# Two attentions of a hybrid block: reordering their last slots, and moving a layer norm into the FFN units

## The edit

The layer norm of a chunk gets its own tables of slots. For chunk 2 at the first attention, statistics and GpSimd's part go from slots 33 and 34 to 35, scaling from 35 to 36, transposes from 36 to 37, the low half from 37 to 38. At the second, scaling goes from slot 35 to 40, transposes and halves from 36 to 41, the low half from 37 to 42. ScalarE's load of the Silu table goes from slot 32 to 35 in the first attention, and one is added in slot 35 of the second. From slot 34 of the second attention TensorE issues both pairs of second scores one after the other, then the maxima, the routing weights and the value products, and only then output transposes and side steps. VectorE makes the last copy of the routing weights (CB) and the last but one of the output (OTS) there in place of ScalarE.

```diff
@@ -331,6 +331,11 @@
 
             return TP if k or c == CHUNKS - 1 else MT
 
+        NORM_STATS = [{17: 0, 25: 1, 35: 2, 41: 3}, {18: 0, 26: 1, 34: 2, 42: 3}]
+        NORM_POOL = [{18: 0, 26: 1, 35: 2, 42: 3}, {18: 0, 26: 1, 34: 2, 42: 3}]
+        NORM_SCALE = [{19: 0, 27: 1, 36: 2, 43: 3}, {19: 0, 27: 1, 40: 2, 43: 3}]
+        NORM_TURN = [{20: 0, 28: 1, 37: 2, 44: 3}, {20: 0, 28: 1, 41: 2, 44: 3}]
+        NORM_LOW = [{21: 0, 29: 1, 38: 2, 45: 3}, {21: 0, 29: 1, 42: 2, 45: 3}]
         FIRST_SLOT = [0, 2]
         PROJECTION_SLOT = {2: 0, 4: 1}
         FEATURE_SLOT = {0: (0, 0)}
@@ -725,11 +730,12 @@
                         pool.wait_ge(s_bc, 16 * 4)
                     pool.tensor_tensor(tiles(c), tiles(c), BO[:, k, :].unsqueeze(1).broadcast_to([P, CT, DM]),
                                        ALU.add).then_inc(A.bo, 1)
-                if n >= 18 and g == 2 and c - 2 < CHUNKS:
-                    scale_and_shift(Lnext, c - 2)
-                if n >= 21 and g == 5 and c - 2 < CHUNKS:
-                    pool.wait_ge(Lnext.xs, c - 1)
-                    pool.tensor_tensor(ch(XL, c - 2, CHUNK), XS[:, :], ch(XH, c - 2, CHUNK).bitcast(f32),
+                if n in NORM_POOL[k]:
+                    scale_and_shift(Lnext, NORM_POOL[k][n])
+                if n in NORM_LOW[k]:
+                    chunk = NORM_LOW[k][n]
+                    pool.wait_ge(Lnext.xs, chunk + 1)
+                    pool.tensor_tensor(ch(XL, chunk, CHUNK), XS[:, :], ch(XH, chunk, CHUNK).bitcast(f32),
                                        ALU.subtract).then_inc(Lnext.xl, 1)
                 if k == 1:
                     for part in POOL_ROUTE_SLOTS[k].get(n, ()):
@@ -888,7 +894,7 @@
                 def output():
 
                     q = (n - 6) // 2
-                    if n % 2 == 0 and 0 <= q < PAIRS:
+                    if n % 2 == 0 and 0 <= q < PAIRS and (k == 0 or q != PAIRS - 2):
                         act.wait_ge(A.pv, 2 * q + 2)
                         if q:
                             act.wait_ge(A.nt, q)
@@ -906,7 +912,7 @@
                         if at == n:
                             high_weight(q)
 
-                if n == WEIGHTS_SLOT[k] + 1:
+                if k == 0 and n == WEIGHTS_SLOT[k] + 1:
                     act.wait_ge(A.e5, 1)
                     act.activation(CB[:, 0:CHUNK], PJ[0:EXPERTS, :], ACT.Copy).then_inc(A.cb, 1)
                 if k == 0:
@@ -925,7 +931,7 @@
                         first_scale(*NORM0_SCALE[n])
                     if n in NORM0_TURN:
                         first_high_half(NORM0_TURN[n])
-                    if n == 32:
+                    if n == 35:
                         act.activation(scratch[:, :], NEG[:, 0:1], ACT.Silu)
                     if n < ITEMS and g == 2:
                         act.wait_ge(A.vm, c + 1)
@@ -947,17 +953,22 @@
                         biased_rows(c + 1, PROJECTION_SLOT[g - 1], PJ)
                     probabilities(0, n - 4)
                     output()
+                    if n == 35:
+                        act.activation(scratch[:, :], NEG[:, 0:1], ACT.Silu)
                 if n >= 14 and g == 6 and c - 1 < CHUNKS:
                     act.wait_ge(A.e1, c)
                     act.activation(OTT[:, :], TP[:, :], ACT.Copy).then_inc(A.ott, 1)
-                if n >= 19 and g == 3 and c - 2 < CHUNKS:
-                    act.wait_ge(Lnext.nb, 2 * (c - 1))
+                if n in NORM_SCALE[k]:
+                    chunk = NORM_SCALE[k][n]
+                    act.wait_ge(Lnext.nb, 2 * (chunk + 1))
+                    if chunk:
+                        act.wait_ge(Lnext.xt, chunk)
                     for t in range(CT // 2):
-                        i = act.activation(XN[:, t, :], X[:, (c - 2) * CT + t, :], ACT.Identity,
+                        i = act.activation(XN[:, t, :], X[:, chunk * CT + t, :], ACT.Identity,
                                            bias=NB[:, t:t + 1], scale=RS[:, t:t + 1])
                     i.then_inc(Lnext.xn, 1)
-                if n >= 20 and g == 4 and c - 2 < CHUNKS:
-                    halves(Lnext, c - 2)
+                if n in NORM_TURN[k]:
+                    halves(Lnext, NORM_TURN[k][n])
                 if n >= ROUTER_SLOT[k] and g == ROUTER_SLOT[k] % SLOTS:
                     r = (n - ROUTER_SLOT[k]) // SLOTS
                     act.wait_ge(A.e4, r + 1)
@@ -1208,7 +1219,7 @@
                     if g == 3 and c >= 3 and k == 1:
                         pe.wait_ge(A.th, c - 2)
                     if g == 5 and c >= 2:
-                        pe.wait_ge(Lnext.xs, c - 1)
+                        pe.wait_ge(Lnext.xs, sum(m < n for m in NORM_TURN[k]))
                     for t in range(CT):
                         m = pe.transpose(TP[:, P * t:P * (t + 1)], OTS[:, P * t:P * (t + 1)], ident[:, :])
                     m.then_inc(A.nt, 1)
@@ -1233,6 +1244,8 @@
                         bias_columns()
                     if n >= 14 and g == 6 and c - 1 < CHUNKS:
                         pe.wait_ge(A.nm, HG * c)
+                        if n - 1 in NORM_TURN[k]:
+                            pe.wait_ge(Lnext.xs, NORM_TURN[k][n - 1] + 1)
                         for t in range(CT):
                             m = pe.transpose(TP[:, P * t:P * (t + 1)], OTOK[:, t, :], ident[:, :])
                         m.then_inc(A.e1, 1)
@@ -1244,15 +1257,17 @@
                             m = pe.matmul(TP[:, P * t:P * (t + 1)], OTT[:, P * t:P * (t + 1)], WO[:, k, :],
                                           start=True, stop=True)
                         m.then_inc(A.e2, 1)
-                    if n >= 20 and g == 4 and c - 2 < CHUNKS:
-                        pe.wait_ge(Lnext.xn, 2 * (c - 1))
-                        if c <= CHUNKS:
+                    if n in NORM_TURN[k]:
+                        pe.wait_ge(Lnext.xn, 2 * (NORM_TURN[k][n] + 1))
+                        if n < ITEMS:
                             pe.wait_ge(A.nm, HG * (c - 1) + 3)
-                        elif k == 0:
+                        elif n < 38:
+                            pe.wait_ge(A.nm, PAIRS)
+                        elif k == 0 or n < 42:
                             pe.wait_ge(A.res, CHUNKS)
                         else:
                             pe.wait_ge(A.th, CHUNKS - 1)
-                        turn(Lnext, c - 2)
+                        turn(Lnext, NORM_TURN[k][n])
                     if k == 0 and n >= 22 and g == 6:
                         pe.wait_ge(Lnext.xs, c - 1)
                         if c == 2:
@@ -1282,7 +1297,7 @@
                     values_product(n - 4)
                     if n and n in FEATURE_SLOT:
                         features(*FEATURE_SLOT[n])
-                else:
+                elif n < ITEMS + 2:
                     scores(0, n - 2)
                     scores_less_maxima(1, n - 4)
                     maxima(n - 3)
@@ -1296,11 +1311,18 @@
                     scores(1, n - 2)
                     scores_less_maxima(0, n - 4)
                     values_product(n - 5)
-                if n == WEIGHTS_SLOT[k]:
-                    if k == 0:
+                else:
+                    scores_less_maxima(1, n - 4)
+                    scores_less_maxima(0, n - 4)
+                    maxima(n - 3)
+                    if n == WEIGHTS_SLOT[k]:
                         pe.wait_ge(A.vd, CHUNKS)
-                    else:
-                        pe.wait_ge(A.vd, CHUNKS)
+                        routing_weights(A, 0, PJ)
+                    values_product(n - 5)
+                    output_turn()
+                    side_steps()
+                if k == 0 and n == WEIGHTS_SLOT[k]:
+                    pe.wait_ge(A.vd, CHUNKS)
                     routing_weights(A, 0, PJ)
 
             def routing_weights(A, c, bank):
@@ -1629,10 +1651,10 @@
 
                     if n >= 16 and g == 0 and c - 2 < CHUNKS:
                         residual()
-                    if n >= 17 and g == (2 if k else 1) and c - 2 < CHUNKS:
-                        dve.wait_ge(A.res, c - 1)
-                        norm_stats(Lnext, c - 2)
-                        norm_aggregate(Lnext, c - 2)
+                    if n in NORM_STATS[k]:
+                        dve.wait_ge(A.res, NORM_STATS[k][n] + 1)
+                        norm_stats(Lnext, NORM_STATS[k][n])
+                        norm_aggregate(Lnext, NORM_STATS[k][n])
                     for part in DVE_ROUTE_SLOTS[k].get(n, ()):
                         route(A, 0, part)
 
@@ -1660,6 +1682,12 @@
                     maxima(0, n - 2)
                     queries_with_maxima(n - 3)
                     maxima(1, n - 2)
+                    if n == WEIGHTS_SLOT[k]:
+                        dve.wait_ge(A.e5, 1)
+                        dve.tensor_copy(CB[:, 0:CHUNK], PJ[0:EXPERTS, :]).then_inc(A.cb, 1)
+                        dve.wait_ge(A.pv, 2 * PAIRS - 2)
+                        dve.wait_ge(A.nt, PAIRS - 2)
```

(1 more changed line is left out.)

## The program it belongs to

```python
def block(x):                                      # x: 8 x 256 x 128, f32: 2048 tokens
    x = x + linear_attention(layernorm(x))         # 16 heads of 8, causal: elu(q)+1, elu(k)+1, running sums
    x = x + ffn(layernorm(x))
    x = x + softmax_attention(layernorm(x))        # 16 heads of 8, 256 x 256 scores per head and batch
    x = x + ffn(layernorm(x))                      # the same weights again
    return x

def ffn(x):
    combine = top4_of_16(sigmoid(x @ router_w.T) + bias)       # two groups of four chosen first
    routed = sum(combine[:, e] * ((silu(x @ gate_w[e]) * (x @ up_w[e])) @ down_w[e]) for e in range(16))
    return routed + (silu(x @ sh_gate_w) * (x @ sh_up_w)) @ sh_down_w
```

## Where the time went without the edit

| | |
|---|---|
| times of three runs | 553.9, 556.0, 558.52 us; median 556.0 |
| profiled execution | 559.11 us, span on the core 557.4 us, mean granted TensorE clock 0.975 |
| busy share | TensorE 93%, VectorE 73%, ScalarE 61%, GpSimd 61% |
| 80 to 100 us (end of the first attention) | TensorE busy 18.43 of 20 |
| 110 to 120 and 130 to 140 us (first chunk of the first FFN) | TensorE busy 8.74 and 8.49 of 10, GpSimd 9.61 and 6.97 |
| 380 to 400 us (end of the second attention) | TensorE busy 18.29 of 20, ScalarE 14.06 |
| 400 to 450 us (first chunk of the second FFN) | TensorE busy 48.83 of 50, ScalarE 29.35, VectorE 36.80 |
| granted clock | 1.00 in most stretches, 0.74 in 260 to 280, 0.76 in 330 to 340, 0.69 in 370 to 380 |

### Its profile

One profiled execution on the slowest core, in us unless ns is written; L12 is line 12 of the kernel. 1 busy time (PEld: TensorE's weight loads), 2 busy tenths in 40 slices (PEclk: granted clock), 3 DMA queues, 4 the chain that ended last, 5 costly groups with the idle time before them and its releaser, 6 DMA issues.

```text
span 557.4 us, 11771 instructions
## 1 busy us (share of the span) xinstructions
PE 520.1 (93%) x3801; PEld 394.2 (71%) x3801; DVE 407.5 (73%) x1098; ACT 340.4 (61%) x606; POOL 337.9 (61%) x429
## 2 busy tenths in 40 slices
PE   7888989998999999998878989898899999999997
PEld 7666556877888888885545656555578888888885
DVE  4678797676787886676787886978278686686564
ACT  3777766665565556555567675656855655555553
POOL 5897683698767877684613042230488685776663
PEclk9999999999999999999699997969999999999999
DMA  7486870732634233347423344110433444364241
GB/s 178 138 268 192 256 226 5 132 115 67 127 121 127 78 133 92 114 130 246 151 80 102 128 133 125 52 36 2 83 110 110 94 140 123 97 142 131 86 146 38
DMA packets 48566, 67.60 MB, mean 121 GB/s; under 512 B 6641, under 2 KB 18946, under 8 KB 48514
## 3 DMA queue, kind: packets, MB, share of 16 engines
q1 hardware_dynamic: 45408, 66.47, 41.1%
q10 hardware_dynamic: 3106, 0.48, 0.5%
HBM read 53.56 MB, written 13.37 MB: 120 GB/s over the span
## 4 chain that ended last, share of the span: by engine, by line
PE 67%; ACT 11%; DVE 7%; POOL 6%; issue 5%; DMA 3%; SPq 1%; POOLq 0%; DVEq 0%; ACTq 0%
PE bank L1006 15%; PE bank L1008 15%; PE bank L1007 15%; ACT PT L885 6%; PE bank L1128 4%; PE bank L1183 4%; PE bank L1160 2%; DVE PT L1571 2%; POOL KS L745 2%; DMA head_rows<-PHI 2%; PE bank L1013 1%; DVE MEXP L1588 1%; PE bank L1107 1%; PE bank L1071 1%; DMA KS<-head_rows 1%
## 5 line engine op out<-in xcount | busy, mean ns | idle before, releaser
L745 POOL TENSOR_TENSOR KS<-PT,QS 128x512 fp32r<-128x512 f32 x143 | 184.6, 1292 | 85.1 <-ACT QS L981 79.5
L976 ACT ACTIVATE bank<-bank 128x512 f32<-128x512 f32 x128 | 74.6, 582 | 103.5 <-PE bank L1008 102.9
L1685 DVE TENSOR_TENSOR PT<-CS,bank 128x512 f32<-128x512 f32 x128 | 87.6, 684 | 57.6 <-PE bank L1008 56.3
L1006 PE MATMUL bank<-XH,WH 128*128 128x512 f32 (+1 forms) x288 | 114.9, 399 | 0.0
L1008 PE MATMUL bank<-XH,WL 128*128 128x512 f32 (+1 forms) x288 | 112.3, 390 | 0.0
L1007 PE MATMUL bank<-XL,WH 128*128 128x512 f32 (+1 forms) x288 | 112.2, 390 | 0.0
L1588 DVE TENSOR_REDUCE MEXP<-bank 128x4 f32<-128x1024 f32 x64 | 78.3, 1224 | 25.4 <-PE bank L1128 24.5
L1690 DVE TENSOR_TENSOR PT<-PT,bank 128x512 f32<-128x512 f32 x128 | 88.0, 688 | 8.3 <-ACT bank L976 0.3
L981 ACT ACTIVATE QS<-PT 128x512 fp32r<-128x512 f32 x144 | 89.9, 624 | 6.2 <-DVE PT L1690 5.9
L885 ACT ACTIVATE PT<-bank 128x1024 f32<-128x1024 f32 x64 | 65.6, 1026 | 41.3 <-PE bank L1160 41.0
L1183 PE MATMUL bank<-PT,V 128*32 128x256 f32 (+1 forms) x1024 | 65.6, 376 | 0.8 <-ACT OTS L899 0.4
(11 more groups left out here) (208 smaller groups left out, 803.9 us busy)
## 6 DMA issues: line engine op xcount, KB each, us to landing
CS<-combine_rows SPq DMA_DIRECT2D x128, 256.0 KB, 3.2
head_rows<-HP SPq DMA_DIRECT2D x28, 256.0 KB, 3.1
QS<-head_rows SPq DMA_DIRECT2D x28, 256.0 KB, 3.0
KS<-head_rows SPq DMA_DIRECT2D x28, 256.0 KB, 3.7
head_rows<-PHI SPq DMA_DIRECT2D x14, 256.0 KB, 3.7
stage<-in_L_ffn_gate_w_dram SPq DMA_DIRECT2D x5, 192.0 KB, 3.9
stage<-in_L_ffn_up_w_dram SPq DMA_DIRECT2D x5, 192.0 KB, 3.9
stage<-in_L_ffn_down_w_dram SPq DMA_DIRECT2D x5, 192.0 KB, 4.5
```

Of the source, the lines that this page charges most:

```text
L745: pool.tensor_tensor(GL[:, (u - 1) % 3, :], GG[:, (u - 1) % 3, :], GH[:, (u - 1) % 3, :].bitcast(f32), ALU.subtract).then_inc(F.gl, 1)
L976: act.activation(TH[:, u, :] if u < SHARED else G[u % 3][:, :], G[u % 3][:, :], ACT.Silu).then_inc(F.th, 1)
L1006: pe.matmul(out, wh, vh, start=start, stop=False)
L1685: dve.tensor_tensor(ab, CS[:, e % CBUFS, :], U[u % 3][:, :], ALU.mult).then_inc(F.b, 1)
```

## Forecast, written ahead of the run

Both FFN stages were taken to be bound by TensorE, so gains could come only at the attentions' ends: -0.8 - 1.5 + 0.6 - 0.6 + 1.3 = -1.0 us, giving 555.0 us, range 552.3 to 557.8.

## Measured

Change in run time: +0.67%.

Over 19 runs each the changed kernel takes 560.24 us (median) and the kernel before 556.42 us; the ratio is 1.0067 with a 95% interval of 1.0048 to 1.0086, 3.7 us. The profiled execution has a span of 560.2 us where the one before had 557.4 us.

What follows compares the result with a forecast made beforehand.

Steps and rivals of the forecast that it cites:

- The first end brings 0.8 us in all: End of the first attention: only TensorE's idle times come back, about -0.8 us.
- the first FFN begins earlier by 0.37 us and some tenths: First attention's end: the 0.37 us wait before the last value products goes, plus some tenths before it.
- The second FFN begins 1.5 us earlier: Second attention's end: paired second scores and no chunk 2 transposes there; FFN begins near 395.0 instead of 396.53, -1.5 us.
- The 0.64 us behind the table load go, the transposes come back at 0.6 us: Second FFN: TensorE's wait for normalised output, delayed by the Silu table load, goes (-0.6); chunk 2's transposes return (+0.6).
- The router products wait 1.3 us for two ScalarE copies: Second FFN, slots 41 and 42: nothing of TensorE's between transposes and router products, a new bare stall of about 1.3 us.
- The second end nets -0.2 us: End of the second attention and start of its FFN: gains and the new stall together give about -0.2 us.
- The state of the clock weighs more than this sum: Whole kernel: its three times already differ by 4.6 us and the granted clock falls to 0.69 in one stretch.
- The way to the other side: First FFN units: ScalarE far behind, new stall 3 us or more, moved chunk 2 work stalls TensorE again; 558 us.

Runs made afterwards that it cites:

- second part alone: The changed kernel with the first attention's tables and table load as before, so only the second attention's part: 557.05 us, ratio 1.0024 to the kernel before.
- first part alone: The changed kernel with the second attention's tables, TensorE order, copies and table load as before: 559.29 us, ratio 1.0050 to the kernel before.

## Review

### Why the prediction was wrong

The main cause of the slowdown is a bare wait of TensorE in the first FFN. The change put the transposes of chunk 2's norm directly behind the transposes of the last attention output, into the same PSUM bank, and moved the statistics that feed them from slot 33 to 35. TensorE, which had no wait there before, now stands idle for 2.35 us. The first attention's part of the change alone took 559.29 us (ratio 1.0050 to the kernel before, where the whole change has 1.0067); the same part with that one wait taken away, by another bank and the early statistics, took 556.22 us (ratio 0.9972).

Point by point:

- **The first end brings 0.8 us in all: wrong, and this is the step that failed.** The prediction added up TensorE's idle times that the change would take away there and put the cost of the moved transposes at nothing. It did not ask what they would meet in slot 37. There stand the output's transposes, and only when VectorE has read their bank can the norm's follow; in the kernel before, that reading ended at 101.59 us with nobody waiting. Its own reasoning on slots 41 and 42 of the second attention (two dependent steps of TensorE with nothing of its own between) was not applied to slot 37. The later statistics made it worse: GpSimd's rows were ready at 100.45 us, and with the bank changed but the statistics still late 1.24 us of idle time remained. In place of -0.8 us this end brought +1.96 us in the profiled execution of the changed kernel, counted from the same earlier wait of TensorE, and 0.50%, 2.8 us, in the times of this part alone.
- **Within it, the first FFN begins earlier by 0.37 us and some tenths: right in kind, too large in size.** Once statistics and table load stood behind the masks the wait of 0.37 us was gone; counted from the same earlier wait the FFN began 0.43 us earlier, so the tenths came to less than one.
- **The second FFN begins 1.5 us earlier: right,** 1.54 us.
- **The 0.64 us behind the table load go, the transposes come back at 0.6 us: right.** The wait is gone from the trace and the transposes took 0.60 us. A wait of 0.53 us for GpSimd, 18 us into the FFN, went too and was not in the sum. The Trainium skill (ScalarE: Activation LUTs, "What ACT_TABLE_LOAD costs") puts the load itself at about 1283 ns; the trace agrees, the loads at both ends take 1.28 us.
- **The router products wait 1.3 us for two ScalarE copies: right,** 1.18 us.
- **The second end nets -0.2 us: not settled by the times, and two terms were missing.** The second part alone took 557.05 us, ratio 1.0024 (0.9997 to 1.0052). By its waits it should gain: 1.54 + 0.64 + 0.53 - 0.60 - 1.18 = 0.9 us.
- **"The state of the clock weighs more than this sum": half right.** It was named as a scatter that the change leaves alone. But in the profiled executions the clock fell just behind new waits: after 1.18 us in the changed kernel and in the second part alone, after 1.20 us with such a wait put into the kernel before, and after 2.35 us in the first part alone. It didn't fall after the same 2.35 us in the changed kernel, after 1.24 us with the bank changed, after 1.10 us with the router products moved, or after 1.21 us with chunk 3's norm moved too. Nor did it fall after two waits for GpSimd in the first FFN that the kernel before has as well (1.26 us at 117.13 us and 1.51 us at 133.26 us): all ten profiled executions have both, at 1.2 to 1.3 and at 1.5 us, and the granted clock is 1.00 behind each. So a bare wait of this length is not enough for a fall.
- **The way to the other side (558 us, by ScalarE being behind in the first FFN units) was close in time and not in cause.** ScalarE's Silu at 99.70 us was a link of the chain, but the wait was at another step than the one named.

What stays open: how much of the 3.7 us is clock, and whether the change brings the clock down. Call the span times one minus the mean granted clock the clock loss: it is 11.3 us on average over the runs of the changed kernel and of the second part alone, and 9.1 for the kernel before. Within a kernel, 1 us more of it goes with only 0.59 us more time, so this difference stands for about 1.3 of the 3.3 us by which these means of the times differ, and at equal clock the changed kernel is an estimated 2.0 us slower than before, its first part alone 2.4 us slower and its second part alone 0.6 us faster (standard errors 0.2 to 0.3 us). A bare wait of 1.20 us put into the kernel before raised neither the clock loss (9.6 us against 10.2 beside it) nor the time by more than 0.09% (interval -0.27 to 0.45%), and with the router's wait taken out of the second part the clock loss was 9.8 us. With standard errors of 0.8 to 1.1 us for each of these means they can't be told apart.

### What to carry to other kernels

When a step is moved on the engine that bounds the kernel, look at what stands directly ahead of it in its new slot: if that step writes the same buffer, or something that another engine must first read, the whole round trip through that engine becomes idle time: here 2.35 us in the first FFN, where the earlier start had brought 0.43 us, and 1.18 us in the second, of the 1.54 us that it had brought. Ask of every input of the moved step when it is ready, since taking away the last one only uncovers the next: with the bank free the wait was still 1.24 us. And moving the feeding steps later together with the step is not neutral, for the bounding engine reaches its new slot at its own time, whether or not the feeders do. When the cost of such a wait is looked for, compare distances between two fixed steps inside one execution: here they repeated within 0.06 us, where the times of one kernel differ by over 5 us.

### What was not expected of the hardware

- A single idle time of TensorE of 1.2 us, in a stretch where it was otherwise busy, can be followed by a fall from 2.4 to 1.2 GHz: 512-column products went from 0.23 to 0.43 us apart, the granted clock was 0.50 in a row of 2 us, and it was back at 1.00 in the row that begins 4 to 7 us behind the wait. The same wait was followed by it in one execution and not in another (2.35 us: 1.00 throughout in the changed kernel, 0.50 in the first part alone), and in none of the ten profiled executions after the 1.2 to 1.3 and the 1.5 us for GpSimd in the first FFN. That a removed wait is worth more than its length on average is not shown: between the first part with its wait of 2.35 us and without, the ratios differ by 0.78% (4.3 us), but the two were measured beside different runs of the kernel before, and at equal clock the estimate is 2.6 us (standard error 0.3).
- The granted clock accounts for most of the spread of one and the same kernel: over 71 runs of the kernel before, time and clock loss go together with a correlation of 0.93. Two runs of the changed kernel took 556.06 us (clock 0.991) and 562.23 us (0.976). But of a microsecond that the mean clock counts as lost, only 0.54 us came out in the time of the kernel before.
